# W1 as the stationary operand in f32, the sequence model's stages reordered, and first gathers indexed by the slot table

## The edit

- Tile loop, first product: a 128x128 block of W1 is the stationary operand and the 128 gathered rows (by channel) move, in plain f32; the hidden values come out by channel, so the transposes behind them are gone, and so are the splits of W1 and x. Each tile's W1 (1 MB) is fetched from HBM into one of two buffers.
- Tile loop, second product: all eight blocks of W2 and of the hidden values are split, where four were. The split of W2 is double buffered.
- W2 is loaded during the batches; the late loads are gone.
- The first two gathers read their row numbers from the slot table without a copy.
- Batches: B, C and x are activated right behind the convolution's taps; the first two head pairs of a batch, the gram and the transposes of x are worked out at the end of the batch before; the expert logits of a batch are computed behind the next batch's first down products, and go to another bank.

The diff, cut to its core:

```diff
+        w1 = [spare[:, i, :].rearrange("p (k f) -> p k f", k=KD) for i in range(2)]
...
-        w1_hi = split("w1_hi", [P, 2, KD, FF], "dense")
-        w1_lo = split("w1_lo", [P, 2, KD, FF], "dense", at=2 * KD * FF)
+        w2_parts = split("w2_parts", [P, 2, 2, KF, D], "dense")
...
+        xT = h[:].rearrange("p a (k t) -> p a k t", t=P)
+
+        KH = KF // 2
         hs = xhT[:, :]
-        hsT = xres_h1T[:, :].rearrange("p (k t) -> p k t", k=KF)
+        hs_parts = [split("hs_hi", [P, KF * P], "xres_h1T"), split("hs_lo", [P, KF * P], "x", at=HALF * D)]
+
+        def w2_half(q, part, n):
+            return w2_parts[:, q, part, n * KH:(n + 1) * KH, :].rearrange("p f d -> p (f d)")
+
+        def hs_half(part, n):
+            return hs_parts[part][:, n * KH * P:(n + 1) * KH * P]
         eo = [xf[:, i, :] for i in range(2)]
         eo_last = h1[:, 0, :]
         idx_last = sb("idx_last", [P, 1], I32)
...
+        def batches_held(eng, body):
+
+            with eng.Fori(0, LASTB - 1) as b:
+                body(b, False, False)
+            body(LASTB - 1, False, True)
+            body(LASTB, True, False)
...
             for e in range(NE):
-                sp.dma_start(w1s[:, e], d["w1T"][e].rearrange("(k p) f -> p k f", p=P)).then_inc(s["ld_w1"], 16)
-            for e in range(LATE0):
-                sp.dma_start(w2s[:, e], d["w2T"][e].rearrange("(k p) n -> p k n", p=P)).then_inc(s["ld_w2a"], 16)
+                sp.dma_start(w2s[:, e], d["w2T"][e].rearrange("(k p) n -> p k n", p=P)).then_inc(s["ld_w2"], 16)
...
-                if last:
-                    sp.wait_ge(s["y_ps"], NH * BATCH)
-                    for e in (1, 2):
-                        late(e)
-                    sp.wait_ge(s["g_ready"], 2 * BATCH)
-                    for e in (3, 4, 5):
-                        late(e)
-                    sp.wait_ge(s["ssq_ps"], BATCH)
...
+            def fetch_w1(t, par):
+                if isinstance(t, int) and t < 2:
+                    sp.wait_ge(s["y_ps"], NH * BATCH)
+                else:
+                    sp.wait_ge(s["hid_ps"], 2 * (t - 1))
+                e = expert_of(sp, t)
+                matrix = d["w1T"][bass.ds(e, 1)].rearrange("e (k p) f -> p (e k) f", p=P)
+                if isinstance(t, int) and t == 0:
+                    for columns, landed in ((slice(0, FF // 2), s["w1_first"]), (slice(FF // 2, FF), w1_in[0])):
+                        sp.dma_start(w1[0][:, :, columns], matrix[:, :, columns]).then_inc(landed, 16)
+                else:
+                    sp.dma_start(w1[par], matrix).then_inc(w1_in[par], 16)
+
+            sp.wait_ge(s["tile_ready"], 1)
+            for t in range(MIN_TILES // 8 + 1):
+                fetch_w1(t, t % 2)
+            store_base(LASTB)
+
+            def fetch_body(t, par, m):
+                fetch_w1(t, par)
+            tiles_from_3(sp, fetch_body)
...
-            for par in range(2):
-                copy_idx(chain, idx_in[par], par)
-            chain.settle_alone()
-            for par in range(2):
-                fetch(par)
+            for t in range(2):
+                fetch(t, slot[:, t:t + 1])
...
             def silu_conv(i):
-                act.wait_ge(s["conv_ready"], CT * (i + 1))
+                act.wait_ge(s["conv_ready"], CT * i + 1)
                 act.activation(Bn, xch[0:NS, CT - 1, :], ACT.Silu).then_inc(s["bc_ready"], 1)
                 act.activation(Cn, xch[NS:2 * NS, CT - 1, :], ACT.Silu).then_inc(s["bc_ready"], 1)
+                act.wait_ge(s["conv_ready"], CT * (i + 1))
                 xc = xch[:, 0:KI, :].rearrange("p c t -> p (c t)")
                 act.activation(xc, xc, ACT.Silu).then_inc(s["xs_ready"], 1)
...
+            def round_w2(t, par, e, n):
+
+                at = slice(n * KH, (n + 1) * KH)
+                act.copy(w2_half(1 - par, 0, n), w2s[:, bass.ds(e, 1), at, :].rearrange("p e k d -> p (e k d)"))\
+                    .then_inc(s["w2_hi_ready"], 1)
+
+            def hidden(t, par, n, first):
+
+                act.wait_ge(s["hid_ps"], 2 * t + n + 1)
+                if not first:
+                    act.wait_ge(s["hs_ready"], 2 * (t - 1) + n + 1)
+                act.activation(hs[:, n * 512:(n + 1) * 512], pH[par][n][:, :], ACT.Silu).then_inc(s["hid_ready"], 1)
+
+            def round_hs(t, n, first):
+
+                act.wait_ge(s["hid_ready"], 2 * t + n + 1)
+                if not first:
+                    act.wait_ge((s["half_ps"], s["eo_ps"])[n], t)
+                act.copy(hs_half(0, n), hs[:, n * 512:(n + 1) * 512]).then_inc(s["hs_hi_ready"], 1)
...
+                if not (m is None and t == 1):
+                    act.wait_ge(s["eo_ps"], t - 1)
+                round_w2(t, par, e, 0)
+                round_w2(t, par, e, 1)
+                hidden(t, par, 0, False)
+                hidden(t, par, 1, False)
+                round_hs(t, 0, False)
+                round_hs(t, 1, False)
...
+            def logits(b, to):
+
+                pe.wait_ge(s["h1T_ready"], b + 1)
+                for half in range(HALF):
+                    ins = product(to[:, half * NE:(half + 1) * NE],
+                                  [(tok(h1T, k, half), mgate[:, k, :]) for k in range(KD)])
+                ins.then_inc(s["lg_ps"], 1)
+
+            project_expert(0)
+            first_downs(0)
+            pe.wait_ge(s["xdt_ready"], HALF)
...
                 if not last:
                     ffn_up(i, 0)
                     ffn_up(i, 1)
+                    state_gram(i)
+                    pe.wait_ge(s["dat_ready"], i + 1)
+                    pe.wait_ge(s["ssq_ready"], b + 1)
+                    x_by_token(i)
                     ffn_up(i, 2)
+                    if not hold:
+                        ffn_up(i, 3)
+                        project_expert(i)
+                    pe.wait_ge(s["xdt_ready"], HALF * (i + 1))
 
                 pe.wait_ge(s["h1_ready"], HALF * (b + 1))
                 to_channels(tB, h1).then_inc(s["h1T_ps"], 1)
-                if not last:
-                    ffn_up(i, 3)
-                    state_gram(i)
-                    pe.wait_ge(s["dat_ready"], i + 1)
                 if last:
                     meanwhile(1)
-                pe.wait_ge(s["h1T_ready"], b + 1)
-                for half in range(HALF):
-                    ins = product(tA[:, half * NE:(half + 1) * NE],
-                                  [(tok(h1T, k, half), mgate[:, k, :]) for k in range(KD)])
-                ins.then_inc(s["lg_ps"], 1)
-                if not last:
-                    x_by_token(i, b + 1)
-            batches(pe, body)
+                    logits(b, tA)
+                elif not hold:
+                    first_downs(i)
+                    logits(b, pS[:, HALF * (NH + NE):])
+            batches_held(pe, body)
...
-            def hidden(t, par, first):
+            def hidden(t, par, nth):
 
                 pe.wait_ge(s["xT_ready"], t + 1)
-                pe.wait_ge(s["w1_ready"], KD * (t + 1))
+                if isinstance(t, int) and t == 0:
+                    pe.wait_ge(s["w1_first"], 16)
+                else:
+                    pe.wait_ge(w1_in[par], 16 * nth)
                 for n in range(2):
-                    if not first:
-                        pe.wait_ge(s["hid_ready"], 2 * (t - 1) + n + 1)
-                    triples = []
-                    for k in range(KD):
-                        w_hi, w_lo = [w[:, par, k, n * 512:(n + 1) * 512] for w in (w1_hi, w1_lo)]
-                        x_hi, x_lo = xT_hi[:, par, k, :], xT_lo[:, par, k, :]
-                        triples += [(x_hi, w_hi), (x_hi, w_lo), (x_lo, w_hi)]
-                    product((pG, pY0)[n][:, :], triples).then_inc(s["hid_ps"], 1)
-
-            def hidden_T(t, first):
-                for n in range(2):
-                    pe.wait_ge(s["hid_ready"], 2 * t + n + 1)
-                    if not first:
-                        pe.wait_ge(s["hsT_ready"], 2 * (t - 1) + 2 - n)
-                    for k in range(KF // 2):
-                        f = n * (KF // 2) + k
-                        ins = pe.transpose(pW[n][:, k * P:(k + 1) * P], hs[:, f * P:(f + 1) * P], ident)
-                    ins.then_inc(s["hid_T"], 1)
-
-            def down(t, first):
-                e = expert_of(pe, t)
-                pe.wait_ge(s["hsT_ready"], 2 * t + 1)
+                    if isinstance(t, int) and t == 0 and n == 1:
+                        pe.wait_ge(w1_in[par], 16)
+                    if not (isinstance(t, int) and t < 2):
+                        pe.wait_ge(s["hid_ready"], 2 * (t - 2) + n + 1)
+                    for j in range(KH):
+                        f = n * KH + j
+                        for k in range(KD):
+                            ins = pe.matmul(pH[par][n][:, j * P:(j + 1) * P],
+                                            w1[par][:, k, f * P:(f + 1) * P], xT[:, par, k, :],
```

(211 more changed lines are left out.)

194 lines of the change are left out of this document (65 added, 129 removed).

## The computation

```
xn  = layernorm(x)
h1  = mamba2(rmsnorm(xn)) + xn                     # in_proj, conv of 4 taps, scan over 8 heads, gate, out_proj
xf  = rmsnorm(h1);  logits = xf @ gate.T           # 8 experts, the 2 largest per token
moe = sum over the 2 experts: weight * (silu(xf @ w1[e].T) @ w2[e].T)      # FF = 1024
ffn = layernorm(relu(xn @ up)**2 @ down + (xn @ expert) * (sum of the 2 largest of xn @ fgate))
out = x + h1 + moe + ffn                           # all f32
```

## The kernel as it stood

| what | value |
|---|---|
| measured time, median of 3 | 342.91 us |
| profiled execution, its own time / span | 345.43 us / 343.2 us |
| TensorE (PE) busy | 303.7 us, 88% |
| VectorE (DVE) / ScalarE (ACT) / GpSimd (POOL) busy | 249.4 / 181.4 / 132.3 us |
| PE busy in 35 to 155 us (batches) | 112.8 of 120 us |
| PE busy in 155 to 185 us (end of last batch, sorting) | 19.3 of 30 us, granted clock 0.78 |
| PE busy in 230 to 310 us (tiles) | 80.0 of 80 us, granted clock 1.00 |
| first hidden product starts | 187.3 us |
| last tile: hidden products end / down products end | 324.8 / 333.7 us |
| `tile_ei` and `slot` tables written | 180.0 and 180.4 us |
| HBM traffic, mean | 107 GB/s |

### Its profile

One profiled execution on the slowest core, in us unless ns is written; L12 is line 12 of the kernel. 1 busy time (PEld: TensorE's weight loads), 2 busy tenths in 40 slices (PEclk: granted clock), 3 DMA queues, 4 the chain that ended last, 5 costly groups with the idle time before them and its releaser, 6 DMA issues.

```text
span 343.2 us, 6323 instructions
## 1 busy us (share of the span) xinstructions
PE 303.7 (88%) x1684; PEld 256.4 (75%) x1685; DVE 249.4 (73%) x500; ACT 181.4 (53%) x303; POOL 132.3 (39%) x194
## 2 busy tenths in 40 slices
PE   1998999999999899969527999999999999999970
PEld 1887688786887688747324878988899888988860
DVE  3288968387666968297797688888887888788860
ACT  1765643834726633801205775577756776577710
POOL 5440244304541244301117224656454454545431
PEclk9999999989999999989955899999999999999997
DMA  7935997510231005102994112321322222221311
GB/s 245 364 122 163 413 411 254 198 47 0 80 105 62 0 1 184 41 20 82 349 335 132 54 46 33 47 46 31 43 33 36 40 33 43 39 37 31 45 31 15
DMA packets 22652, 36.82 MB, mean 107 GB/s; under 512 B 1760, under 2 KB 17680, under 8 KB 22640
## 3 DMA queue, kind: packets, MB, share of 16 engines
q1 hardware_dynamic: 18656, 31.05, 26.1%
q0 software_dynamic: 3984, 5.64, 9.9%
HBM read 31.64 MB, written 5.04 MB: 107 GB/s over the span
## 4 chain that ended last, share of the span: by engine, by line
PE 66%; DVE 11%; DMA 6%; ACT 6%; issue 5%; SPq 2%; POOL 1%; DVEq 1%; ACTq 0%; POOLq 0%
PE bank L781 29%; PE bank L1056 9%; PE bank L1065 8%; PE bank L883 6%; PE bank L1046 4%; PE bank L899 3%; DMA x<-in_x 3%; DMA xf_s<-xf 2%; PE bank L936 2%; DVE w2s L1246 2%; DVE w2s L1155 2%; PE bank L1022 1%; ACT w2s L653 1%; DVE w2s L1261 1%; SPq L303 1%
## 5 line engine op out<-in xcount | busy, mean ns | idle before, releaser
L781 PE MATMUL bank<-xhT,dense 128*128 128x256 f32 x272 | 62.5, 387 | 0.0
L781 PEld LDWEIGHTS bank<-xhT,dense 128*128 128x128 f32 x272 | 52.3, 195 | 7.6
L1421 DVE TENSOR_TENSOR w_lo<-w1s,w_hi 128x1024 fp32r<-128x1024 f32 x42 | 49.6, 1220 | 4.8 <-ACT w_hi L724 3.8
L724 ACT CAST w_hi<-w1s 128x1024 fp32r x42 | 42.0, 1048 | 10.5 <-DVE tile_ei L1404 9.3
L737 ACT CAST w_hi<-w2s 128x1024 fp32r x20 | 20.9, 1047 | 43.1 <-PE bank L1065 43.0
L543 POOL DMA_INDIRECT out<-xf,idx_out x19 | 31.1, 1635 | 31.8 <-DVE xf L1482 28.5
L1056 PE MATMUL bank<-w2s,xres_h1T 128*128 x160 | 38.0, 380 | 0.9 <-DVE xres_h1T L1436 0.9
L883 PE MATMUL bank<-dense,w2s 128*128 128x256 f32 x128 | 36.3, 423 | 0.0
L781 PE MATMUL bank<-w_hi,xT_hi 128*128 128x512 f32 x80 | 34.3, 428 | 1.7 <-DVE xT_lo L1412 1.6
L525 POOL DMA_INDIRECT xn<-xf_s,idx_in x23 | 26.2, 1138 | 19.3 <-POOL idx_in L522 13.0
L781 PE MATMUL bank<-w_hi,xT_lo 128*128 128x512 f32 x80 | 32.2, 403 | 0.0
(11 more groups left out here) (204 smaller groups left out, 586.6 us busy)
## 6 DMA issues: line engine op xcount, KB each, us to landing
w1s<-in_w1T SPq DMA_DIRECT2D x8, 1024.0 KB, 15.9
w2s<-in_w2T SPq DMA_DIRECT2D x8, 1024.0 KB, 11.0
dense<-da_s SPq DMA_DIRECT2D x8, 512.0 KB, 4.2
w2s<-q_s SPq DMA_DIRECT2D x4, 512.0 KB, 3.9
dense<-in_in_projT SPq DMA_DIRECT2D x1, 1160.0 KB, 6.7
dense<-in_up SPq DMA_DIRECT2D x1, 1024.0 KB, 8.9
dense<-in_down SPq DMA_DIRECT2D x1, 1024.0 KB, 11.5
xf_s<-xf SPq DMA_DIRECT2D x4, 256.0 KB, 2.2
```

The costliest lines, as they stand in the source:

```text
L724: act.copy(w1_hi[:, par:par + 1, k], w1s[:, bass.ds(e, 1), k]).then_inc(s["w1_hi_ready"], 1)
L781: ins = pe.matmul(out_, l, r, start=(n == 0), stop=(n == len(pairs) - 1))
L1421: ve.tensor_tensor(w1_lo[:, par:par + 1, k], w1s[:, bass.ds(e, 1), k], w1_hi[:, par:par + 1, k].bitcast(F32), ALU.subtract).then_inc(s["w1 ...
```

## Forecast, written ahead of the run

TensorE, never idle in the tile loop, was taken as the bound there. From 343 us, 5 (steady tiles), 2.5 (tail), 1 (entry) and 3.5 (batches) were subtracted to give 331 us, with 322 to 341 us for 8 times in 10.

## Timing with the edit

The edit saved 0.9% of the run time.

The kernel takes 341.33 us after the change (median of 7 runs, 340.34 to 342.0), against 344.47 us before in the same comparison (342.67 to 345.23): a ratio of 0.991, 95% interval 0.9882 to 0.9938. About 3 us are gained where 12 were forecast. The profiled executions took 345.43 us before and 340.58 us after, so their marks lie somewhat further apart than the medians.

What follows compares the result with a forecast made beforehand.

Steps and rivals of the forecast that it cites:

- steady tiles: Tile loop: a tile falls from 7.02 us to 6.6 to 6.9 us, about 0.3 us less; 5 us over some 17 tiles.
- tail: After the last tile's hidden product: its down product no longer waits for the late W2 split; some 2.5 of 8.9 us go.
- entry: Slot table to first tile: without index copies and first splits 2 us, less f32's cost at low clock; 1 us in the sum.
- batches: Batches: PE waits 7.1 us for first decays and the logits' input; the new order recovers 3 to 4 us, summed as 3.5.
- W1's fetch hides beside the gather: Entry of the tile loop: fetching W1 runs beside the gather; the sum gives it no cost.
- The feared other side: Tile loop: weight load hides badly behind 128 columns, 0.15 us per instruction, tile 7.9 us, 351 us total; slower by over 1%: 0.11.
- an instruction of 8 columns shows the weight load alone: Hidden product: eight 8-column instructions take 1.03 us, some 0.11 to 0.13 us each, taken as the weight load alone.

## Afterwards

### Why the prediction was wrong

It forecast 331 us, as 343 − 5 (steady tiles) − 2.5 (tail) − 1 (entry) − 3.5 (batches). The kernel takes 341.3 us, against 344.5 us before.

**Main cause of the missing gain: a stall ahead of the fourth tile that the prediction did not see.** W1 is now fetched for each tile by SyncE, and the fetch for tile 3 stands in SyncE's program behind the store of the last batch's base (the part of the output to which the experts' rows are added). SyncE waits for that base until 200.9 us, although the buffer was free at 193.5 us; W1 lands at 208.05 us. TensorE idles 3.0 us, its granted clock falls to 0.50, and the 32 f32 products take 6.78 us where 3.57 us is usual: 19.8 us for two tiles that should take 13.3 us, 6.5 us lost. With this store alone moved to ScalarE's queue the kernel took 336.9 us against 344.5 us, ratio 0.977 (0.971 to 0.982) in place of 0.991: by these ratios some 5 of the 10 us that were missing, an estimate. With the store left and TensorE kept busy during the wait, the products took 3.83 us, so nearly half of the loss is the clock. The step that failed is "W1's fetch hides beside the gather", with which the sum put the fetch at nothing: TensorE did not wait for W1 in tiles 0 to 2, but it waited 3.0 us in tile 3, as the order of the fetches behind the first three in the queue's program was not read. The Trainium skill, "TensorE: Matmul & The Clock Gate", section "HAM oscillation — how this bites in real kernels", describes the same pattern: TensorE waits for a DMA, its clock is throttled, and the next tile starts cold. The trace agrees, with 3.0 us of wait and then 6.78 us against 3.57 us.

**The tile: right.** Forecast 6.6 to 6.9 us with f32 instructions of 0.11 to 0.12 us; measured 6.66 us and 0.112 us. From tile 4 to tile 19 this gave 15 × 0.36 = 5.4 us. The feared other side, a weight load that hides badly behind 128 columns, did not come. The forecast's reason, that an instruction of 8 columns shows the weight load alone, was not tested, and the row that it named gives 0.129 us and not 0.11 to 0.13 us.

**The tail: mis-sized, 2.5 us forecast, about 0.3 us measured.** The last down product does end sooner behind the last hidden product (328.9 − 321.5 = 7.4 us, before 8.9 us), by 1.5 us and not by 2.5 us. But this hidden product itself takes 3.57 us where it took 2.77 us, so 0.8 us are left, counted from its start. And the last scatter starts at 331.4 us, 13.5 us behind the start of tile 19's hidden products, as before. The sum stopped at TensorE and left out the chain behind it: the last scatter but one waits for VectorE's rows until 326.3 us and lands at 330.2 us, and a copy of the row numbers and the wait for it take 1.2 us more. With the store moved to ScalarE's queue, where TensorE ran ahead, the distance rose to 15.1 us; with one wait fewer per pass on GpSimd in addition, it was 13.4 us. It was 15.2 and 15.1 us too in two executions that changed only the first gathers and had the stall, but 1.4 and 1.7 us shorter, so GpSimd had little to spare.

**The entry: mis-sized, a gain of 1 us forecast, a loss of 0.7 us measured.** From the slot table to the first hidden product it was 6.9 us and is 7.6 us: the first gather starts 1.15 us behind the table in place of 1.96 us, but takes 5.14 us in place of 3.28 us, which is more than the index copies had cost. Putting the copies back (5.71 us) or holding back tile 1's W1 (5.25 us) did not shorten it; the cause stays open, and the fetch of tile 0's W1, which runs beside it, is a suspect that no run has tested.

**The batches: near in size by luck, wrong in reason.** 3.5 us were forecast from TensorE's waits for the first decays and for the logits' input (5.1 and 2.0 us); the slot table came 4.4 us earlier. (The forecast also kept the slot table at 180.4 us, which a gain in the batches ahead of it contradicts; it came at 176.0 us.) The wait for the logits' input did go, but another product now waits 1.4 us for ScalarE; TensorE waits 6.8 us for the heads where it waited 5.1 us, and batches 1 and 2 start within 0.6 us of where they did. The gain is at the entry of the last batch, where the wait for the first heads was 2.97 us and is 1.40 us, and where FFN work of the batch is kept back behind these heads: they start 5.8 us earlier. With that work put ahead again and all else of the change left, they started 5.1 us later than with it kept back, and the table came at 178.7 us in place of 176.0 us. So 2.7 of the 4.4 us are this work's in the traces; the kernel took 342.3 us (ratio 0.9945, 0.9915 to 0.9974), which is not clear of 0.991. The other 1.7 us stay open.

### What to carry to other kernels

When a load moves into a loop, read the whole program of the queue that issues it: a store that waits for something else ahead of the load delays it, however early its buffer is free. A wait of TensorE is to be priced with what follows at the low clock, here 3.0 us of wait and 3.2 us of slow products. And when the bounding engine gets faster by some per cent, sum the next chain too, with its waits and landings: here, with the stall removed, GpSimd's gathers and scatters took back 1.6 of the 4.7 us by which TensorE reached the last tile sooner.

### What the runs showed of the hardware that was not expected

A f32 product with a 128x128 stationary block and 128 moving columns takes 0.112 us per instruction over 32 of them at a granted clock of 1.00, each with a block of its own; half of the 0.216 us that a f32 instruction of 256 columns took before is 0.108 us, so loading a block for each costs next to nothing there. Tile 0's same 32 products took from 5.29 to 6.78 us over the profiled executions, as the granted clock came back from 0.50 sooner or later; marks behind it can therefore differ by 1.5 us between two executions of one kernel. Filling a wait of 3 us with products of constants kept the granted clock at 1.00 (3.83 us in place of 6.78 us for the products behind it). In two other executions, idle waits of 2.84 and 2.92 us were followed, too, by products that started at a granted clock of 0.50 and 0.53.
